# Cross-attention and FFN layers on eight cores: last heads turn with a two-step query product, weights loaded together and split from its first step

**Profile.** How to read it: one execution, slowest core, us unless ns; L and a number is a source line. 1 busy time by engine, 2 the same in 40 slices (tenths; PEclk the granted TensorE clock), 3 DMA queues, 4 the chain that set the end, 5 groups by cost and what they waited for, 6 DMA issues and landing times. The chain is left out here.

```text
span 1285.8 us, 18456 instructions; the slowest of 8 cores (1277.0 to 1285.8 us)
## 1 busy us (share of the span) xinstructions
PE 1214.9 (94%) x5802; PEld 892.7 (69%) x5802; DVE 1121.6 (87%) x1547; ACT 1043.6 (81%) x1865; POOL 947.9 (74%) x736
## 2 busy tenths in 40 slices
PE   4899999999999999999999999999988889987898
PEld 2577777777777777777777777777657666665687
DVE  5999999999999999999999999999878577867522
ACT  4699999999999999999999999999896456777411
POOL 3589999999998999999998899999886233225210
PEclk9999999999999999999999999999998799998999
DMA  5876666555655455465655555555744210027301
GB/s 152 163 159 132 139 145 159 126 133 135 130 123 126 115 128 135 115 133 127 139 127 131 115 116 140 123 121 117 174 125 141 91 56 18 25 92 260 115 25 41
DMA packets 166756, 156.50 MB, mean 122 GB/s; under 512 B 11906, under 2 KB 145860, under 8 KB 165380
## 3 DMA queue, kind: packets, MB, share of 16 engines
q1 hardware_dynamic: 166660, 155.33, 49.7%
HBM read 78.74 MB, written 9.44 MB: 69 GB/s over the span
## 5 line engine op out<-in xcount | busy, mean ns | idle before, releaser
L764 POOL TENSOR_TENSOR a_q_T_lo<-a_q_T_raw,a_q_T_hi 128x512 fp32r<-128x512 f32 x256 | 329.9, 1300 | 8.8 <-ACT a_q_T_raw L1110 7.7
L756 POOL TENSOR_TENSOR a_q_sm<-a_q_sm,a_q_inv 128x1024 f32<-128x1024 f32 x128 | 243.9, 1905 | 75.9 <-DVE a_q_inv L1337 75.8
L842 PE MATMUL a_qT_and_c<-a_k_expT,a_ctxT 128*128 128x512 f32 x512 | 261.3, 592 | 0.9 <-issue 0.9
L850 PEld LDWEIGHTS a_qT_and_c<-a_ident,a_q_sm 128*128 128x128 f32 x1024 | 126.5, 140 | 118.4 <-issue 95.4
L1109 ACT CAST a_q_T_hi<-a_qT_and_c 128x512 fp32r<-128x512 f32 x256 | 155.7, 608 | 40.9 <-PE a_qT_and_c L850 40.9
L1308 DVE TENSOR_REDUCE a_k_neg<-a_k_bank 128x1 f32<-128x1024 f32 x126 | 151.1, 1199 | 11.1 <-PE a_k_bank L97 8.7
L850 PE MATMUL a_qT_and_c<-a_ident,a_q_sm 128*128 128x128 f32 x1024 | 153.8, 273 | 6.9 <-ACT a_q_T_raw L1110 4.9
L1095 ACT ACTIVATE a_k_exp<-a_k_bank,a_k_neg 128x1024 f32<-128x1024 f32 x126 | 143.0, 1135 | 20.3 <-DVE a_k_neg L1308 20.1
L1325 DVE TENSOR_TENSOR a_q_sm<-a_q_wide,a_q_neg 128x1024 f32<-128x1024 f32 x128 | 156.4, 1222 | 3.0 <-PE a_qT_and_c L850 0.6
L1110 ACT COPY a_q_T_raw<-a_qT_and_c 128x512 f32<-128x512 f32 x256 | 158.5, 619 | 0.0
L1319 DVE TENSOR_REDUCE a_q_neg<-a_q_wide 128x16 f32<-128x1024 f32 x128 | 152.0, 1187 | 5.3 <-PE a_q_wide L97 5.1
(11 more groups left out here) (295 smaller groups left out, 2894.7 us busy)
## 6 DMA issues: line engine op xcount, KB each, us to landing
a_k_expT<-a_k_blocks SPq DMA_DIRECT2D x512, 128.0 KB, 3.3
a_ctx_raw<-in_ctx_dram SPq DMA_DIRECT2D x32, 512.0 KB, 4.7
a_x<-in_x_dram SPq DMA_DIRECT2D x32, 512.0 KB, 3.8
a_ctxT<-in_ctx_T_dram SPq DMA_DIRECT2D x32, 512.0 KB, 3.3
wq_raw<-in_L_xattn_Wq_dram SPq DMA_DIRECT2D x8, 512.0 KB, 7.2
wo_raw<-in_L_xattn_Wo_dram SPq DMA_DIRECT2D x4, 1024.0 KB, 11.5
sign_raw<-in_L_ffn_sign_dram SPq DMA_DIRECT2D x4, 1024.0 KB, 12.7
x_scratch<-a_o SPq DMA_DIRECT2D x4, 512.0 KB, 3.2
```

Of the source, the lines that this page charges most:

```text
L756: nc.gpsimd.tensor_tensor(sm, sm, q_inv[n % 2][:, :].unsqueeze(2).to_broadcast([P, 2 * H0, D0]), ALU.mult).then_inc(q_normed, 1)
L764: nc.gpsimd.tensor_tensor(lo, raw, hi.bitcast(F32), ALU.subtract).then_inc(q_low, 1)
L842: nc.tensor.matmul(c_bank[:, :], ctxT[i % 2][:, m], k_expT[i % 2][:, m], start=(m == 0), stop=(m == KT - 1)).then_inc(c_step, 1)
L850: mm = nc.tensor.transpose(qT_bank[:, t * P:(t + 1) * P], q_sm[s // 2 % NPAIR][:, at:at + P], ident[:, :])
```

**Timings so far.**

| what | value |
|---|---|
| median of 3 runs | 1289.24 us |
| the profiled execution's own time | 1287.63 us |
| its span, slowest core (core 3) | 1285.8 us |
| spans of the 8 cores | 1277.0 to 1285.8 us |
| TensorE matmuls, busy | 1214.9 us (94%) |
| VectorE, ScalarE, GpSimd, busy | 87%, 81%, 74% |
| TensorE busy, 1060 to 1160 us (turns 1 and 2) | 19.33, 16.23, 20.00, 16.31 and 16.80 of 20 us each |
| TensorE busy, 1160 to 1200 us (turn 3) | 15.30 and 15.92 of 20 us |
| granted clock, same two stretches | 0.74 and 1.00 |
| DMA share, same two stretches | 1.00 and 0.18 |
| last instruction of the heads block on ScalarE, end | 1195.7 us |

**Reference program.**

```python
def _L1_xattn_ref(query, key, value, Wq, Wk, Wv, Wo):   # 32 query heads, 8 key/value heads, head size 32
    ...
    q = (query @ Wq).reshape(b, sq, NUM_HEADS, HEAD_DIM).transpose(0, 2, 1, 3)
    ...
    scores = jnp.einsum('bhqd,bhkd->bhqk', q, k) * scale
    probs = jax.nn.softmax(scores, axis=-1)
    out = jnp.einsum('bhqk,bhkd->bhqd', probs, v)
    out = out.transpose(0, 2, 1, 3).reshape(b, sq, DIM)
    return out @ Wo

def _L1_ffn_ref(x, sign, scale):
    s = jax.nn.softplus(scale)
    return jnp.einsum('bsi,io->bso', x, sign) * s

x = x + _L0_xattn_ref(_layernorm(x), ctx, ctx, ...)
x = x + _L0_ffn_ref(_layernorm(x), ...)
x = x + _L1_xattn_ref(_layernorm(x), ctx, ctx, ...)
x = x + _L1_ffn_ref(_layernorm(x), L1_ffn_sign, L1_ffn_scale)
```

**Patch.** In the turn before the last (turn 2, `qk.index == OWN - 1`) the query product of batch 3 is done in steps 2 and 3, a whole half of the columns in each, where it took steps 2 to 5. SyncE issues the loads of `Wo`, of the heads of batches 0 and 1, and of the sign weights, in one go in turn 2, after that turn's other transfers; before, they were issued in turn 3, the sign weights behind the store of batch 2's heads. In turn 3 the high parts of `Wo` are cast one per step from step 0 on (before: from step 3, two each in steps 7 and 8), the low parts one step later, and the eight tiles of `project_out` go to steps 3 to 9 (two in step 7), where they stood in steps 6 to 9 with four in the last. The splits of the two batches of heads move from steps 2 and 6 to 1 and 5 on ScalarE and from behind groups 3 and 7 to behind groups 1 and 5 on GpSimd.

```diff
@@ -40,9 +40,9 @@
 KVD = KV1 * D1
 UQ = UH + BOT
 MASKED = 1e30
-WO_HIGH_AT = {3: (0,), 4: (1,), 5: (2,), 6: (3,), 7: (4, 5), 8: (6, 7)}
-WO_LOW_AT = {4: (0,), 5: (1,), 6: (2,), 7: (3,), 8: (4, 5), 9: (6, 7)}
-WO_USED_AT = {6: (0,), 7: (1,), 8: (2, 3), 9: (4, 5, 6, 7)}
+WO_HIGH_AT = {0: (0,), 1: (1,), 2: (2,), 3: (3,), 4: (4,), 5: (5,), 6: (6,), 7: (7,)}
+WO_LOW_AT = {1: (0,), 2: (1,), 3: (2,), 4: (3,), 5: (4,), 6: (5,), 7: (6,), 8: (7,)}
+WO_USED_AT = {3: (0,), 4: (1,), 5: (2,), 6: (3,), 7: (4, 5), 8: (6,), 9: (7,)}
 FFN_KEPT = 44 * 1024 // 4
 NORM_SHIFT = 256.0
 LN_EXP, EXP_TANH = "natural_log_exp_and_others", "exp_and_others"
@@ -1517,10 +1517,20 @@
                 sems.zero_before(nc)
 
             def turn(eng, before, i, qk, ffn, first):
-                if i is not None and i.index == OWN - 1:
-
-                    need(sp, q_ready, i, 2)
-                    need(sp, x2_made, i, 1)
+                if first is not None and first.index > 1:
+                    load_x1(first)
+                if before is not None:
+                    if qk is not None:
+                        load_kv(qk)
+                    need(sp, o_copied, before, 2)
+                    sp.dma_start(o_dram[before.index], o_sb[before.odd][:, :, :].rearrange("p a b -> p (a b)")).then_inc(o_out.sems[before.odd], 16)
+                if ffn is not None:
+                    need(sp, x2_made, ffn, 1)
+                    sp.dma_start(x2_dram[ffn.index], x2[ffn.odd][:, :]).then_inc(x2_out.sems[ffn.odd], 16)
+                if qk is not None and qk.index == OWN - 1:
+
+                    need(sp, q_ready, qk, 2)
+                    need(sp, x2_made, qk, 1)
                     for n in range(KT // 2):
                         if n == 2:
                             for b in range(2):
@@ -1528,19 +1538,8 @@
                                 sp.dma_start(f.out_raw[b][:, :, :].rearrange("p t c -> p (t c)"),
                                              o_dram[b]).then_inc(next_loaded[0], 16)
                         sp.dma_start(next_raw[0][:, 2 * n:2 * n + 2], w["L1_xattn_Wo"][:, 2 * n:2 * n + 2]).then_inc(s_raw[n], 16)
-                if first is not None and first.index > 1:
-                    load_x1(first)
-                if before is not None:
-                    if qk is not None:
-                        load_kv(qk)
-                    need(sp, o_copied, before, 2)
-                    sp.dma_start(o_dram[before.index], o_sb[before.odd][:, :, :].rearrange("p a b -> p (a b)")).then_inc(o_out.sems[before.odd], 16)
-                if i is not None and i.index == OWN - 1:
                     for n in range(0, KT, 2):
                         sp.dma_start(next_raw[1][:, n:n + 2], w["L1_ffn_sign"][:, n:n + 2]).then_inc(next_loaded[1], 16)
-                if ffn is not None:
-                    need(sp, x2_made, ffn, 1)
-                    sp.dma_start(x2_dram[ffn.index], x2[ffn.odd][:, :]).then_inc(x2_out.sems[ffn.odd], 16)
 
             schedule(start, turn)(sp)
             f.x2_out, f.o_out = x2_out, o_out
@@ -1580,7 +1579,7 @@
                         pr = prob[:, g % 4].rearrange("p (r k) -> p r k", r=REP)
                         nc.gpsimd.tensor_tensor(pr, pr, s_inv[g % 2][:, :].unsqueeze(2).to_broadcast([P, REP, P]),
                                                 ALU.mult).then_inc(s_normed.sem, 1)
-                        if i.index == OWN - 1 and g in (3, 7):
+                        if i.index == OWN - 1 and g in (1, 5):
                             low_out(g // 4)
                 if first is not None:
                     add_h(first)
@@ -1716,7 +1715,11 @@
                         if s == 0:
                             turn_h2(qk)
                         elif 2 <= s <= 5:
-                            make_q(qk, (s - 2) // 2, s % 2)
+                            if qk.index < OWN - 1:
+                                make_q(qk, (s - 2) // 2, s % 2)
+                            elif s < 4:
+                                make_q(qk, s - 2, 0)
+                                make_q(qk, s - 2, 1)
                             if s == 4:
                                 turn_k(qk, 0)
                         elif s == 8:
@@ -1848,7 +1851,7 @@
                     if i is not None and i.index == OWN - 1:
                         for n in WO_HIGH_AT.get(s, ()):
                             high_wo(n)
-                        if s in (2, 6):
+                        if s in (1, 5):
                             high_out(s // 4)
                     if ffn is not None and ffn.index > 0:
                         if s == 0:
```

**Predicted.** The prediction took TensorE and the softmax chain to bound the last two turns alternately, so turn 3's end counts. Its sum was 1289.2 + 2.7 (turn 2) - 2.5 (even split) = 1289.4 us, range 1286.0 to 1292.5.

**Effect.** About level: a run takes 0.21% more time than it did.

| | before | after |
|---|---|---|
| median of 20 runs | 1288.89 us | 1292.1 us |
| lowest | 1286.7 us | 1289.87 us |
| ratio after / before | | 1.0021, 95% interval 1.0013 to 1.0029 |
| the profiled execution's own time | 1287.63 us | 1291.96 us |
| its span, slowest core | 1285.8 us (core 3) | 1290.2 us (core 6) |

The kernel became 0.21% slower, about 2.7 us. The forecast was 1289.4 us, "within 0.2%"; the time lies in its range, and just over its line for slower, from which the interval (0.13% to 0.29%) can't tell it.

A forecast was written before the change was run, and what follows sets the result against it.

The forecast's parts named there:

- within 0.2%: Whole kernel: time stays within 0.2% of before, given chance 0.50; forecast 1289.4 us.
- its line for slower: Whole kernel: slower by over 0.2%, given chance 0.25.
- Turn 2 pays 2.7 us: Turn 2: key transposes get one more quarter of the query product ahead of them, so the tail slips about 2.7 us.
- what releases the tail: Turn 2: ScalarE's cast waits for the key transposes, VectorE's subtraction for that cast, and the next score maximum stands behind it.
- 2 to 3 us back from the even split: Turn 3: spreading projection tiles evenly saves 4.8 us in the last step, partly lost in early steps; 2 to 3 us back.
- the three that leave the last step: Turn 3, last step: three tiles fewer at 1.36 us each plus a 0.69 us wait, 4.8 us.
- What the prediction named as the brakes: Turn 3, early steps: ScalarE's casts sit ahead of the first exponentials, and the first tile waits for GpSimd's low part.
- The earlier loads earn nothing: Loads: weights' issue waits for the query product, ending some 3 us sooner, but ScalarE's weight casts waited for no transfer.
- The way it named for a faster kernel: Turns 2 and 3: key path slips only 1 us, split gives 4.8 us; 1285.4 us; faster by over 0.2% had chance 0.25.

**Why the prediction was right in its range and too low by its own terms.**

**What made the kernel slower.** It is the two-step query product in the turn before the last. On its own, in the kernel before, it lengthened the stretch from that turn's row transposes to the last turn's first product with values from 32.0 to 36.0 and 36.2 us, and the slowest of four cores from 1284.9 to 1289.7 us (these runs are read on cores 0 to 3). With it taken out of the changed kernel that stretch was 32.15 us again and the slowest of the four cores took 1285.3 us. In the changed kernel the stretch grew by 4.2 us (mean of 8 cores), the last turn gave back 0.6 us, and the third block took 0.7 us more. That is +4.3 us, and the two profiled executions differ by as much (1287.63 and 1291.96 us), in part by chance: the mean span of the cores grew by 3.7 us, since this part of the program began 0.6 us earlier, and the profiled execution of the kernel before was 1.3 us under the median of its runs. Over all runs the ratio is 1.0021, about 2.7 us (1.7 to 3.7).

**"Turn 2 pays 2.7 us": right in sign and place, the term mis-sized.** The first key transposes came 2.65 us later, as forecast (15.65 to 18.3 us behind the row transposes). But the turn lost 4.2 us. The prediction took the key transposes for what releases the tail. With the transposes put back ahead of the last quarter of the product they came 3.8 us earlier, and the stretch still took 36.4 us. ScalarE's cast of the keys stands in its program behind a copy that needs step 4's transposes of probabilities, and so did not move ahead. With that cast and VectorE's subtraction moved ahead as well, the stretch took 34.5 us: 1.7 of the 4.2 us came back, though the kernel's time did not show it (ratio 1.0025 to before). The remaining 2.5 us go with what the prediction did not price: the scores of step 4 themselves. They stood behind two of the product's four quarters and now stand behind all four, 2 x 2.7 = 5.4 us more TensorE work; VectorE waited 5.13 us for them and ScalarE 3.68 us for the transposes beside them. The product's work is the same in total, but the softmax chain of the last groups starts late and then runs with TensorE waiting for it, 2.48 and 2.63 us at a time. That the scores' lateness is what costs the 2.5 us is read from these rows and not tested alone; how the 2.5 us divide between it and the place that the subtraction takes ahead of their maximum was not separated.

**The clock is not the main part of the 4 us.** It was lower here too: over the stretch the granted clock was 0.94 to 0.95 on every core before and 0.86 to 0.91 after, and TensorE was busy 27.2 to 27.4 us before and 28.9 to 30.4 us after. But in the changed kernel two cores at 0.91 took 35.95 and 36.15 us and five at 0.86 took 35.92 to 36.12 us (on the eighth, 37.44 us, the row transposes came 1.3 us earlier within their step), and with the key transposes ahead of the last quarter a core at 0.95, the clock of before, took 35.86 us against 36.5 to 36.6 us at 0.86 and 0.91. So by these cores the clock is worth about 0.7 us at most; beyond that, where TensorE was slower it waited less (5.7 to 6.1 us over the stretch at 0.86, 7.1 and 7.2 us at 0.91).

**"2 to 3 us back from the even split": too high.** Turn 3 got 0.6 us shorter in the changed kernel and 0.9 us shorter in the kernel without the two-step product. Not even this is clearly the split's: with the two-step product alone, where the tiles stand in their old steps, the turn took 29.4 and 29.6 us at a granted clock of 1.00, and in the kernel before it took 29.35 us on the core at 1.00 and 30.72 us on the one at 0.84. Seven of the eight tiles move to earlier steps, not five as the prediction says; its sum used the three that leave the last step, and that count is right. The last step did shrink, from 6.9 to 1.8 us. What the prediction named as the brakes was there: the fifth scores came 7.5 us after the turn's first product with values, behind ScalarE's casts, where they had come 5.5 to 6.2 us after it, and the first tile waited for GpSimd's low part (1.49 us on core 6, 0.4 to 1.5 us over the cores). Mis-sized was what that tile does to those behind it. It stands ahead of the sixth group of scores, which came 13.06 us after the turn's first product with values instead of 6.7 to 8.4 us; 2.7 us of that is the tile itself at half clock, against 1.36 us at full clock. From there on TensorE had the rest of the turn before it with hardly a wait. Beginning the split two steps later freed the fifth and sixth scores (5.5 to 6.2 us and 6.7 to 8.4 us again), but then the tile stood ahead of the seventh (13.7 to 15.1 us, before the change 9.9 to 11.7 us) and the turn was 31.0 us long, 1.26 us of it a new wait for the last low part. So the casts at its front are not the main cause of the small gain. That the first tile's place is the cause agrees with all these rows, but no run moved that tile alone.

The half clock at that tile can be read in the rows: in the changed kernel the granted clock of core 6 was 0.67 from 1160 to 1180 us, after TensorE had waited 2.48 and 2.63 us in the ten microseconds ahead, and neighbouring matmuls then start 0.43 us apart instead of 0.23. The Trainium skill, page "TensorE: Matmul & The Clock Gate", section "What's actually happening", names two states, 1.2 GHz when idle or cold and 2.4 GHz when busy; the rows agree.

**"The earlier loads earn nothing": right.** Alone, they left turns and time where they were (1285.2 us against 1284.9 us on the slowest of four cores).

**The sum.** 1289.2 + 2.7 - 2.5 = 1289.4 us should have been 1289.2 + 4.2 - 0.6 = 1292.8 us, and the measured median is 1292.1 us. Two misses in the same direction, 1.5 and 1.9 us, moved a forecast of no change to just over the line. That the range held (it ended at 1292.5 us) owes something to luck: the sum with the measured terms lies outside it. The way it named for a faster kernel, the keys' path slipping by 1 us and the whole 4.8 us from the split, failed in both its parts.

**What stays open.** The third block has the same instructions in all kernels, and on each core at full clock its time behind the first sign product is 66.4 to 66.5 us. Ahead of that it varies by two things: VectorE's first addition, which waits for the load of x, starts 3.7 to 5.9 us after the block's first matmul, and 24 matmuls of the projection ahead of the sign product take 5.6 us at full clock or 6.9 to 8.5 us partly at half clock. The longer kind was seen on 22 of 32 cores in the profiles of kernels with a changed split, on 3 of 12 in those of the kernel before and of the loads alone, and on 1 of 2 with the two-step product alone. That could account for the 0.7 us, and for the split gaining nothing even without the two-step product, but no run isolated it.

**What to carry to other kernels.**

Bunching a filler product into fewer steps doesn't change the tensor engine's work, but it delays what stands behind it, and here a softmax chain that passes through three other engines did not make up for the delay: count the filler between two neighbouring scores, not only what stands ahead of one transfer or transpose. Before moving one instruction to speed up its consumer, read what stands ahead of the consumer in its own engine's program. A tile moved out of a full last step is worth its duration only if the place it moves to is idle at that very moment; here it waited for its operand there, ahead of work that others waited for.

**What the runs showed of the hardware.**

- A projection tile of six matmuls took 1.36 us at full clock and 2.7 us at half clock. On every core of every kernel with the early split the first tile started 10.36 to 10.38 us after the turn's first product with values and the sixth group of scores 13.05 to 13.08 us after it, though the granted clock over these 13 us ran from 0.50 to 0.83 from core to core: up to the tile the wait chain, not the clock, sets the time. The tile itself ran at half clock on all of them.
- In these rows VectorE and GpSimd took turns rather than working side by side. VectorE's subtraction of a 128x1024 weight tile took 1.19 us where it started just ahead of a GpSimd normalization (which then took 1.93 us; elsewhere 1.04 us), and 2.97 us where it started 0.47 us behind a GpSimd subtraction of 128x1024; it ended 1.08 us after that one. The Trainium skill, page "GPSIMD Engine Reference", section "1. Specifications", says that GpSimd shares its SBUF interfaces with VectorE, with contention where a VectorE instruction has two SBUF inputs; this subtraction has two, and the rows agree.
- In one execution the spans of cores that run the same program lie in two groups, 1277.0 to 1278.2 us and 1284.7 to 1285.8 us before the change, 1280.2 to 1282.0 us and 1285.2 to 1290.2 us after it. The kernel's time is that of the slower group.
